# Six per-token stages of a transformer kernel: from one block per stage to one block with the tokens in two halves

## The diff under test

The blocks a1, f1, a2, f2, a3, f3 and the store become one block, with no barrier inside. The own tokens are two halves of 128. While one half is in the heavy steps of a stage (scores and exponentials, or experts), the closing steps of the other half's stage and the opening steps of its next stage are placed between them, in a fixed order written out for each engine. The scores of a half are made two heads at a time (one product of 512 columns for the maxima, four of 128 for the exponentials). "Up" products have 128 tokens instead of 256, so there are twice as many; ScalarE's activations in f3 are of 128x128. In f1 VectorE, not GpSimd, multiplies the two branches. Inverse square roots are taken by GpSimd with a power instead of ScalarE's square root and VectorE's reciprocal. In f2 the peak is each token's own, with no reduction across partitions. All filler products are gone except eight at the opening of the block. The weights of f3 and the constants of later stages are loaded in this block.

The diff, cut to its core (attention's and experts' products, TensorE's order of work, the order of VectorE around f2, and the call):

```diff
+    def root(self, chain, pool, h, nth, src, scale, eps):
+        pool.wait_ge(h.spread, nth + 1)
+        if scale == 1.0:
+            chain(pool.tensor_scalar(h.wide[:, :], src, eps, 1.0, ALU.add, ALU.mult))
+        else:
+            chain(pool.tensor_scalar(h.wide[:, :], src, scale, eps, ALU.mult, ALU.add))
+        pool.tensor_tensor(h.rstd[:, :], h.wide[:, :], self.minus_half[:, :], ALU.pow).then_inc(h.rooted, 1)
...
+    def max_scores(self, pe, t, g):
+        own, h, keys, c = self.own, self.own.halves[t], self.keys, self.c
+        nth = PAIRS * self.order(t) + g
+        bank = own.MAXB[nth % 2]
+        if t == 0 and g == 0:
+            pe.wait_ge(keys.stack_in, 16 * keys.n_stack)
+            if keys.masked:
+                pe.wait_ge(keys.masks_made, 2)
+        at_least(pe, own.max_read, nth - 1)
+        if g % 4 == 0:
+            pe.wait_ge(h.stack_copied, 2 * self.n + g // 4 + 1)
+        q_ = h.qs[0:self.rows, g, :]
...
+            dst = bank[:, :].rearrange("p (h k) -> p h k", h=2)
+            if keys.full_mask:
+                pe.matmul(dst, c.identb[:, :], keys.maskq[:, t, :].unsqueeze(1).to_broadcast([P, 2, S]), start=True, stop=False)
+            i = pe.matmul(dst, q_, c.ks[0:self.rows, self.u, 2 * g:2 * g + 2, :], start=not keys.full_mask,
+                          stop=not keys.causal)
...
+        i.then_inc(own.max_ready, 1)
...
+    def scores(self, pe, t, g):
+        own, h, keys, c = self.own, self.own.halves[t], self.keys, self.c
+        nth = PAIRS * self.order(t) + g
+        bank = own.SCB[nth % 2]
+        at_least(pe, own.exp_done, nth - 1)
+        if g % 4 == 0:
+            pe.wait_ge(h.mT_read, 2 * self.n + g // 4 + 1)
+        tiles, q_ = self.key_tiles(t), h.qs[:, g, :]
...
+        for j in range(2):
+            for k in range(tiles):
+                column = (j * tiles + k) * P
+                i = pe.matmul(bank[:, column:column + P], c.ks[:, self.u, 2 * g + j, k * P:(k + 1) * P], q_,
+                              start=not keys.masked, stop=not keys.masked or (j == 1 and k == tiles - 1))
+        i.then_inc(own.score_ready, 1)
...
+    def exponent(self, act, t, g):
+        own = self.own
+        nth, width = PAIRS * self.order(t) + g, 2 * self.key_tiles(t) * P
+        act.wait_ge(own.score_ready, nth + 1)
+        if g % 2 == 0:
+            at_least(act, own.weighed, 4 * self.order(t) + g // 2 - 1)
+        act.activation(own.probs[:, g % 4, 0:width], own.SCB[nth % 2][:, 0:width], ACT.Exp,
+                       scale=self.SCALE).then_inc(own.exp_done, 1)
...
+    def tensor_step(self, pe, t, g):
+        self.scores(pe, t, g)
+        if g + 5 < PAIRS:
+            self.max_scores(pe, t, g + 5)
+        if g == 3:
+            self.turn_max(pe, t, 1)
+        if g % 2 and g > 1:
+            self.weigh(pe, t, g // 2 - 1)
+    def scalar_step(self, act, t, g):
+        self.exponent(act, t, g)
+        if g == 3:
+            self.take_max(act, t, 1)
+        if g == 6:
+            self.take_values(act, t, 0)
...
+    def up(self, pe, t, e):
+        own, h, nth = self.own, self.own.halves[t], self.unit(t, e)
+        if t == 0 and e == 0:
+            pe.wait_ge(self.weights_in, self.n_weights_in)
+            if self.gated:
+                pe.wait_ge(own.exp_done, PAIRS * OWN * (self.n + 1))
+        if e == 0:
+            pe.wait_ge(h.copied, self.turn_no + 1)
+        at_least(pe, own.hidden_done, max(nth - len(self.banks) + 1, self.first_unit))
+        bank = self.banks[(nth - self.first_unit) % len(self.banks)]
+        for b in range(self.UP):
+            i = pe.matmul(bank[:, b * P:(b + 1) * P], self.w[:, e, b, :], h.xnT, start=True, stop=True)
+        i.then_inc(own.up_ready, 1)
+    def act_unit(self, act, t, e):
+        own, nth = self.own, self.unit(t, e)
+        act.wait_ge(own.up_ready, nth + 1)
+        bank = self.banks[(nth - self.first_unit) % len(self.banks)]
+        if self.gated:
+            slot = nth % self.SLOTS
+            at_least(act, own.hidden_done, nth - self.SLOTS + 1)
+            act.activation(self.act_out[slot], bank[:, 2 * P:4 * P], ACT.Silu).then_inc(own.act_done, 1)
+            return
+        back = nth - self.first_unit - self.RING
+        if back >= 0:
+            act.wait_ge(own.down_ready, self.down_no(back // self.E, back % self.E) + 1)
+        for k in range(self.HB):
+            i = act.activation(self.hidden[nth % self.RING][:, k * P:(k + 1) * P], bank[:, k * P:(k + 1) * P], ACT.Gelu,
+                               bias=self.b1[:, e, k:k + 1])
+        i.then_inc(own.hidden_done, 1)
+    def gate_unit(self, dve, t, e):
+        own, nth = self.own, self.unit(t, e)
+        dve.wait_ge(own.act_done, nth + 1)
+        back = nth - self.first_unit - self.RING
+        if back >= 0:
+            dve.wait_ge(own.down_ready, self.down_no(back // self.E, back % self.E) + 1)
+        bank = self.banks[(nth - self.first_unit) % len(self.banks)]
+        dve.tensor_tensor(self.hidden[nth % self.RING], bank[:, 0:2 * P], self.act_out[nth % self.SLOTS],
+                          ALU.mult).then_inc(own.hidden_done, 1)
...
+    def down(self, pe, t, e):
+        own, h, k = self.own, self.own.halves[t], self.down_no(t, e)
...
+        bank = self.down_bank(t, e)
+        if e == "bias":
+            pe.matmul(bank[:, 0:D], self.gatesT[:, h.columns], self.b2[:, :], start=True, stop=True)\
+              .then_inc(own.down_ready, 1)
+            return
+        nth = self.unit(t, e)
+        pe.wait_ge(own.hidden_done, nth + 1)
+        for i in range(self.HB):
+            ins = pe.matmul(bank[:, 0:D], self.hidden[nth % self.RING][:, i * P:(i + 1) * P], self.w[:, e, self.UP + i, :],
+                            start=(i == 0), stop=(i == self.HB - 1))
+        ins.then_inc(own.down_ready, 1)
...
+    def tensor_step(self, pe, t, e):
+        self.up(pe, t, e)
+        if e >= self.LAG:
+            self.down(pe, t, e - self.LAG)
+        if e - self.LAG == 7 and not self.gated:
+            self.down(pe, t, "bias")
+    def vector_step(self, dve, t, e):
+        if self.gated:
+            self.gate_unit(dve, t, e)
+        if e >= self.LAG:
+            self.add(dve, t, e - self.LAG)
+        if e - self.LAG == 7 and not self.gated:
+            self.add(dve, t, "bias")
...
+    @block.tensor
+    def _(pe):
+        keep_warm(c, pe, MAX1, HEAD_WARM)
+        a1.turn(pe, 0)
+        a1.query(pe, 0)
+        keys2.tensor_keys(pe)
+        keys2.tensor_values(pe)
+        a1.place(pe, 0, 0)
+        a1.place(pe, 0, 1)
+        pe.wait_ge(keys2.k_taken, 1 + keys2.rope)
+        pe.wait_ge(keys2.v_copied, 1)
+        for g in range(5):
+            a1.max_scores(pe, 0, g)
+        a1.turn_max(pe, 0, 0)
+        def open_second(a, g):
+            if g == 0:
+                a.turn(pe, 1)
+            if g == 1:
+                a.query(pe, 1)
+            if g == 2:
+                a.place(pe, 1, 0)
+            if g == 3:
+                a.place(pe, 1, 1)
+            if g >= 4:
+                a.max_scores(pe, 1, g - 4)
+        for g in range(PAIRS):
+            a1.tensor_step(pe, 0, g)
+            open_second(a1, g)
+        a1.weigh(pe, 0, 3)
+        a1.max_scores(pe, 1, 4)
+        a1.turn_max(pe, 1, 0)
+        for g in range(PAIRS):
+            a1.tensor_step(pe, 1, g)
+            if g < 2:
+                a1.turn_heads(pe, 0, g)
+            if g == 2:
+                a1.turn_out(pe, 0)
+            if g == 3:
+                a1.project_out(pe, 0)
+            if g == 7:
+                f1.turn(pe, 0)
+        a1.weigh(pe, 1, 3)
+        f1.score(pe, 0)
+        for e in range(f1.E):
+            f1.tensor_step(pe, 0, e)
+            if e in (0, 1):
+                a1.turn_heads(pe, 1, e)
+            if e == 2:
+                a1.turn_out(pe, 1)
+            if e == 3:
+                a1.project_out(pe, 1)
+            if e == 4:
+                keys3.tensor_keys(pe)
+                keys3.tensor_values(pe)
+            if e == 6:
+                pe.wait_ge(keys3.v_copied, 1)
+                f2.spread_sum(pe, c.psum[MAX1])
+            if e == 7:
+                f1.turn(pe, 1)
+        for e in range(f1.E - f1.LAG, f1.E):
+            f1.down(pe, 0, e)
+        f1.score(pe, 1)
+        for e in range(f1.E):
+            f1.tensor_step(pe, 1, e)
+            if e == 2:
+                a2.turn(pe, 0)
+            if e == 3:
+                a2.query(pe, 0)
+            if e == 5:
+                a2.place(pe, 0, 0)
+                a2.place(pe, 0, 1)
+                pe.wait_ge(keys3.k_taken, 1)
+                pe.wait_ge(f2.divided, 1)
+            if e >= 6:
+                a2.max_scores(pe, 0, 2 * e - 12)
+                a2.max_scores(pe, 0, 2 * e - 11)
+        for e in range(f1.E - f1.LAG, f1.E):
+            f1.down(pe, 1, e)
...
+        f2.turn(pe, 0)
+        a2.turn_heads(pe, 1, 0)
+        a2.turn_heads(pe, 1, 1)
+        f2.multiply(pe, 0)
+        a2.turn_out(pe, 1)
```

(204 more changed lines are left out.)

1113 lines of the change are left out of this document (714 added, 399 removed).

## What the kernel has to compute

```python
# x, ctx: (8 batches, 256 tokens, 128); 16 heads of 8; ln = layer norm
x = x + L0_xattn(ln(x), ctx)
x = x + L0_ffn(ln(x))      # 32 experts, 4 per token, with a capacity counted over all tokens
x = x + L1_xattn(ln(x), ctx)   # biased projections, full mask
x = x + L1_ffn(ln(x))      # rms norm, nearest of 8 experts:
#   h = xn @ up_w[e]; a, g = split(h); y = (a * silu(g)) @ down_w[e]; out = where(ids == e, y, out)
#   return out + skip
x = x + L2_xattn(ln(x), ctx)   # rotary, causal, key mask
x = x + L2_ffn(ln(x)):
    xn = (x - mu) * rsqrt(var + LN_EPS) * ln_gamma + ln_beta
    w_q = clip(round(weight / (mean(abs(weight)) + EPS)), -1.0, 1.0)
    gamma = max(abs(xn))
    xq = clip(xn * QB / gamma, -QB + EPS, QB - EPS)
    return (xq @ w_q) * (gamma * beta / QB)
x = x + L3_xattn(ln(x), ctx)   # key mask
x = x + L3_ffn(ln(x)):     # 16 experts of 4 * 128 hidden, the best 4 weighted
    logits = -dist2(x, keys) + x @ rw.T + rb
    topv, topi = top_k(logits, 4);  w = softmax(topv)
    hidden = gelu(einsum('bld,efd->blef', x, w1) + b1)
    exp_out = einsum('blef,edf->bled', hidden, w2) + b2
    return sum(w * exp_out[topi])
# every attention:
scores = einsum('bhqd,bhkd->bhqk', q, k) / sqrt(8)   # masked
out = softmax(scores) @ v @ Wo.T (+ bo)
```

## Where the time went without the edit

| what | us |
|---|---|
| median of 3 runs (range) | 444.57 (443.18 to 445.52) |
| the profiled execution, slowest core, span | 452.1 (cores 441.5 to 452.1) |
| a0 and f0, from the span's start | 229.5 |
| a1 / a2 / a3 | 35.5 / 34.7 / 34.9 |
| f1 / f2 / f3 with the store | 32.3 / 15.8 / 69.4 |
| filler products on TensorE from 229.5 on, busy | 36.4 |
| ScalarE, one gelu of 128x256 in f3 (x64) | 0.474 |
| ScalarE, one scaled copy of 128x128 in f0 | 0.363 |
| granted TensorE clock, second of 40 slices (TensorE busy there 0.6, in the slice before 0.3) | 0.5 of full speed |

### Profiler output for the unedited kernel

How to read it: one execution, slowest core, us unless ns; L and a number is a source line. 1 busy time by engine, 2 the same in 40 slices (tenths; PEclk the granted TensorE clock), 3 DMA queues, 4 the chain that set the end, 5 groups by cost and what they waited for, 6 DMA issues and landing times. The chain is left out here.

```text
span 452.1 us, 8703 instructions; the slowest of 8 cores (441.5 to 452.1 us)
## 1 busy us (share of the span) xinstructions
PE 394.1 (87%) x3021; PEld 273.7 (61%) x3021; DVE 234.2 (52%) x749; ACT 267.2 (59%) x570; POOL 159.2 (35%) x350
## 2 busy tenths in 40 slices
PE   3697999999989869999968889978885878999996
PEld 1473656666556434889935538946632433689996
DVE  5785777777877341792738232257342552301133
ACT  5175888788877846866645646335621274898400
POOL 7346366456421115598733506412320020000000
PEclk9598999999999999989999999899988899988999
DMA  5524535635564007302039420033110000000000
GB/s 162 123 71 117 166 97 149 183 109 174 145 156 200 1 6 205 155 25 47 2 80 355 198 68 1 0 86 146 36 36 0 1 0 2 6 1 1 1 1 12
DMA packets 39793, 37.56 MB, mean 83 GB/s; under 512 B 3731, under 2 KB 36678, under 8 KB 38726
## 3 DMA queue, kind: packets, MB, share of 16 engines
q1 hardware_dynamic: 39750, 37.01, 27.3%
HBM read 29.78 MB, written 7.21 MB: 82 GB/s over the span
## 5 line engine op out<-in xcount | busy, mean ns | idle before, releaser
L701 DVE TENSOR_REDUCE a_nmax<-bank 128x2 f32<-128x512 f32 x128 | 82.4, 687 | 29.4 <-PE bank L417 29.0
L1664 PE MATMUL bank<-xnT,expert_weights 128*128 128x256 f32 x324 | 79.9, 404 | 0.5 <-ACT xnT L223 0.5
L636 ACT ACTIVATE a_probs<-bank 128x512 f32<-128x512 f32 x128 | 70.1, 609 | 13.9 <-PE bank L440 13.1
L1664 PEld LDWEIGHTS bank<-xnT,expert_weights 128*128 128x128 f32 x324 | 64.1, 202 | 13.4 <-issue 2.5
L1683 PE MATMUL bank<-expert_weights,f_hidden 128*128 128x128 f32 x452 | 53.7, 281 | 0.6 <-issue 0.6
L1683 PEld LDWEIGHTS bank<-expert_weights,f_hidden 128*128 128x128 f32 x452 | 53.4, 197 | 1.1 <-issue 0.7
L417 PE MATMUL bank<-ks,qs 96*128 96x256 bf16 x256 | 49.9, 276 | 4.2 <-DMA ks<-a_k_dram 3.2
L126 PE MATMUL bank<-identb 128*128 128x512 bf16 x167 | 47.1, 416 | 6.7 <-PEq L88 6.7
L440 PE MATMUL bank<-qs,ks 128*128 128x256 bf16 x256 | 49.2, 276 | 1.8 <-ACT qs L604 1.7
L1986 POOL TENSOR_TENSOR f_hidden<-ctxT 128x256 f32<-128x256 f32 x49 | 35.8, 744 | 19.4 <-ACT ctxT L1782 17.8
L458 PE MATMUL bank<-a_probs,vaug 128*32 128x256 f32 x512 | 34.9, 390 | 2.4 <-ACT a_probs L636 2.4
(11 more groups left out here) (337 smaller groups left out, 626.2 us busy)
## 6 DMA issues: line engine op xcount, KB each, us to landing
expert_weights<-in_f_weights SPq DMA_DIRECT2D x8, 1024.0 KB, 12.6
expert_weights<-in_f_weights SPq DMA_DIRECT2D x8, 792.0 KB, 5.9
ks<-a_k_dram SPq DMA_DIRECT2D x32, 96.0 KB, 3.5
expert_weights<-in_f_weights SPq DMA_DIRECT2D x4, 768.0 KB, 8.9
qs<-a_q_dram SPq DMA_DIRECT2D x14, 192.0 KB, 3.2
a_k_dram<-a_parts SPq DMA_DIRECT2D x8, 192.0 KB, 2.0
a_q_dram<-a_parts SPq DMA_DIRECT2D x7, 192.0 KB, 2.3
ks<-a_k_dram SPq DMA_DIRECT2D x6, 192.0 KB, 3.1
```

The source lines that it names most:

```text
L636: act.activation(probs[:, h % (2 * QUARTER), :], c.psum[SCB[(H * b + h) % len(SCB)]][:, :], ACT.Exp, scale=SCALE).then_inc(exp_done, 1)
L701: dve.tensor_reduce(nmax[:, h // 8, :, h % 8], c.psum[MAXB[h % 2]][:, :].rearrange("p (t k) -> p t k", t=2), AXX, ALU.max, negate=True).th ...
L1664: ins = pe.matmul(bank[:, k * OWN_COLUMNS:(k + 1) * OWN_COLUMNS], w[:, e, b, :], c.xnT[:, 0:OWN_COLUMNS], start=True, stop=True)
```

## Forecast, written ahead of the run

It took the attentions as bound by TensorE, VectorE and ScalarE in turn, and f3 by its products. Savings of 32, 5, 4 and 6 us made 47, less 1 to 2 for fixed-order waits: 399 us, range 384 to 424.

## On the chip

New time over old: 1.0124, so slower.

| | median us | range, runs | against before (95% interval) |
|---|---|---|---|
| before | 445.04 | 443.18 to 445.77, 4 | |
| after | 450.98 | 450.69 to 452.87, 4 | 1.0124 (1.0084 to 1.0164) |

The change makes the kernel 1.2% slower; 399 us were forecast.

What follows compares the result with a forecast made beforehand.

Steps and rivals of the forecast that it cites:

- three attentions from 105 to 73 us: a1, a2 and a3: 22 us each plus 7 for the first one's uncovered opening, from 105.1 to about 73, saving 32 us.
- f1 from 32 to 27: Stage f1: from 32.3 to 27 us, with VectorE now also multiplying the branches, saving 5 us.
- f2 from 16 to 12: Stage f2: from 15.8 to 12 us, as both halves' tails are near and little heavy work covers them, saving 4.
- f3 from 69 to 63: Stage f3: from 69.4 to 63 us, with 56 us of products and 46 us of gelus under them, saving 6 us.
- the split of the up products: Up products in f3: 128 columns at 0.109 us each instead of 256 at 0.224, costing TensorE little.
- The bound itself: In the three attentions: 22 us each, bound by TensorE, VectorE and ScalarE in turn.
- The rival, the clock: Without 36.4 us of fillers, remaining waits halve the clock: 399 + 75, about 474 us; slower given a chance of 0.05.

## Looking back

### Why the prediction was wrong

The forecast was 399 us, 46 us saved, from four terms: three attentions from 105 to 73 us, f1 from 32 to 27, f2 from 16 to 12 and f3 from 69 to 63. Measured were 450.98 us against 445.04, and the six stages took 2 to 5 us longer in the profiles instead of 46 us less.

- **Right: the split of the up products is nearly free, and f3 gets its 63 us.** f3 with the store took 63.3 us, 59.0 of it products at full clock; with whole "up" products of 256 columns they were 59.2 us at a clock of 0.99. The gelus of 128x128 at about 0.37 us each stayed under them. The saving of 6 us is in part the clock of the execution that it was counted from: by the same cuts f3 took 67.9 us in that execution, at a clock of 0.96, but 65.2 at 0.99 in another execution of the same order.
- **Wrong in f1**: 31.2 us for a forecast of 27, 31.9 before by the same cuts and 30.1 in an execution of the old order at full clock, so the 5 us were not saved. It holds the tail of a1, the keys of a3 and the opening of a2 besides its experts, and has 30.2 us of products for them.
- **Wrong, and the step that failed: "three attentions from 105.1 to about 73 us (22 each, bound by TensorE, VectorE and ScalarE in turn)".** a1 took 44.1 us instead of 36.1, where about 29 were forecast, and a2 to a3 with f2 83.9 instead of 86.7, where about 56 were. The step took busy times as a bound and assumed that the other half's work covers the waits. The main cause of the slower outcome is that the new order leaves one chain uncovered: VectorE's last maxima, five GpSimd operations of 0.2 us that split them into three bfloat16 parts, TensorE's transpose, ScalarE's copy, then the scores. It comes 12 times. TensorE waited 0.1 us for the split before, and 12.7 us after. With GpSimd making one part instead of three, so one operation instead of five (the lower parts of the maxima left out), the new kernel took 433.3 us, 17.7 less and 2.6% faster than the kernel before; the same edit in the old kernel took nothing off (447.0 beside 446.0). Of the 17.7 us, 9.7 were waiting and 7.7 products that ran shorter at a higher clock. The kernel before took its maxima eight heads ahead of the scores; behind the last maxima of a group it had products of three or four more heads before it turned them. The new one turns a half's first four pairs behind one more pair, and its second four behind one pair's scores and little else.
- **The bound itself was too low.** In the profile before, TensorE's products without fillers were 25.4 us in a1, 22.5 in a2 and 20.5 in a3, together 68.5, so 22 us for each left nothing for any wait; the step had looked at VectorE and ScalarE. Over the six stages they were 156.1 us of the 222.6 before. A forecast of 176 us for the six stages leaves 20 us for all waits, of which there were 66. That sum should have stood beside the sum over stages.
- **The rival, the clock, was named at 474 us with a chance of 5% for slower,** and set aside because the halves would overlap enough; 43.5 us of waits remained. Its mechanism came: in the new order the granted clock was 0.85 in a1 and 0.78 from a2 to a3, against 1.00 and 0.94. By windows that is 0.15 x 44.1 + 0.05 x 31.2 + 0.22 x 83.9 = 26.6 us of full clock lost, some 53 us at 1.2 instead of 2.4 GHz, and the products lasted 23 us longer than before. Its price was mis-sized at 75 us: with 152 fillers put back into the waits the clock returned (0.97 to 0.99) and 20.8 us of the products with it (158.2 us left), yet the kernel took 447.4 us; with 95 of them 445.3. So having the clock back gained 3.5 to 5.7 us in these runs, what the fillers themselves cost included: as the products became shorter, the waiting grew from 43.5 to 61.0 us. The Trainium skill, "TensorE: Matmul & The Clock Gate", section "Terms", gives the penalty as the throttled time times (1 - K/N), half of it here: an estimate of about 27 us. The products agree roughly with that; the kernel's time doesn't, and the measurement decides.
- The slower kernel is a balance: 23 us of waits saved by the halves, and at least as much spent again on longer products, most of it at half clock behind the waits that stayed. The chain's 12.7 us are the largest of those but not all of the 43.5: with one part the clock from a2 to a3 was still 0.79 and the products 171.3 us. Of the 52 us between forecast and result, shortening the chain returned 17.7; the rest was not tested piece by piece. The trace shows further waits, the largest for the normalised halves around f2 (3.5, 2.9 and 1.9 us), and one of those stands behind the same chain in GpSimd's queue.

### What to carry to other kernels

Interleaving two halves covers only those waits behind which the order really puts work of the other half: for each transpose or copy that ends a chain over three engines, count the work between its last input and its first user, and compare it with the chain (here 1.3 us of GpSimd and 0.6 us of ScalarE against one product of 0.4 us). Before believing a forecast by stages, take the busiest engine's real work over the whole stretch, fillers subtracted, and see how little waiting the forecast leaves. Who takes fillers out should read the granted clock again, but expect from it less than the lost cycles, and should put fillers only where the wait is sure to outlast them: 152 fillers took 3.5 us off the kernel with long waits and added 8.3 us to the one with short waits.

### What the runs showed of the hardware

The granted clock fell in stretches where TensorE was busy for much of the time but waited again and again, for up to 2.9 us. From 336 to 346 us its mean was 0.61, with TensorE busy for 6.7 of 10 us; in the next 10 us, with 4.3 us of products, it was 0.66.

```profile
336.00:346.00 10.00, 6.67 (x34) 4.27 (x34) 5.52 (x18) 1.74 (x4) 2.21 (x6) 0.61 0.00 0
346.00:356.00 10.00, 4.26 (x20) 2.46 (x20) 5.79 (x16) 2.65 (x5) 2.20 (x11) 0.66 0.00 1
```

In the profile of the kernel before, f1 and f3 had a mean clock of 0.91 and 0.96 under TensorE's densest work; after, the dense f3 ran at 1.00 throughout. The change did not bring that about. From 399 to 409 us of that profile the clock was 0.81 on the four cores of one die and 0.99 to 1.00 on the four of the other, and in a later execution of the same order (with one part of the maxima) it was 1.00 there on all eight. Why it was 0.81 on one die, no run here shows.

Small operations on GpSimd are not free: a copy or a subtraction of 8 columns took 0.2 us, and in a chain each started 0.28 us after the one before. Five of them last 1.3 us, nearly as long as two reductions of 512 columns on VectorE at 0.69. The power on a single column took 0.55 us.
